# A four-layer graph network kernel: last blocks interleaved, indices ahead of the table store, output in chunks, and one product moved in layer 2

**Trace summary.** How to read it: one execution, slowest core, us unless ns; L and a number is a source line. 1 busy time by engine, 2 the same in 40 slices (tenths; PEclk the granted TensorE clock), 3 DMA queues, 4 the chain that set the end, 5 groups by cost and what they waited for, 6 DMA issues and landing times.

```text
span 4757.5 us, 116893 instructions
## 1 busy us (share of the span) xinstructions
PE 4166.3 (88%) x29963; PEld 2727.0 (57%) x29963; DVE 2767.3 (58%) x7953; ACT 2147.0 (45%) x4605; POOL 3280.4 (69%) x3346
## 2 busy tenths in 40 slices
PE   2899999999899999999799999999987888888883
PEld 1455555555455555555566666666665666666662
DVE  5344444444233333333466666666666888888886
ACT  2455555555355555555466666666651111111110
POOL 0777777777677777777566666666656777777770
PEclk7899999999898988899899999999998999999996
DMA  5555555555466666666555555555544555555552
GB/s 187 161 167 167 170 167 165 164 169 166 147 193 185 194 185 190 191 195 187 154 166 165 165 163 167 163 167 162 168 141 134 160 170 161 166 165 168 163 163 78
DMA packets 498849, 791.98 MB, mean 166 GB/s; under 512 B 157173, under 2 KB 366454, under 8 KB 498678
## 3 DMA queue, kind: packets, MB, share of 16 engines
q0 software_dynamic: 159936, 436.95, 32.7%
q1 hardware_dynamic: 199094, 181.07, 12.7%
q10 hardware_dynamic: 139776, 173.47, 11.1%
HBM read 636.96 MB, written 154.14 MB: 166 GB/s over the span
## 4 chain that ended last, share of the span: by engine, by line
PE 41%; issue 17%; POOL 14%; DVE 12%; DMA 9%; ACT 3%; DVEq 2%; SPq 1%; ACTq 0%; POOLq 0%
POOL rows L561 14%; DMA rows<-table,idx 5%; PE ps_sum L631 5%; PE ps_fold L652 4%; PE ps_edge L677 3%; PE ps_edge L688 3%; PE ps_edge L916 3%; PE ps_edge L697 3%; PE ps_edge L696 3%; PE ps_edge L695 3%; PE ps_edge L693 2%; PE ps_node L577 2%; DVE arena L1184 2%; DVE arena L1183 2%; PE ps_node L578 2%
## 5 line engine op out<-in xcount | busy, mean ns | idle before, releaser
L561 POOL DMA_INDIRECT rows<-table,idx x3332 | 3278.1, 984 | 1295.5 <-issue 1044.6
L1557 ACT COPY parts<-ps_sum 96x256 f32<-96x256 f32 (+1 forms) x1176 | 430.0, 366 | 1558.4 <-PE ps_sum L640 851.7
L631 PE MATMUL ps_sum<-rows,hot 128*32 128x256 f32 x4998 | 587.2, 411 | 77.6 <-DMA rows<-table,idx 52.6
L652 PEld LDWEIGHTS ps_fold<-stacked,parts 96*128 96x128 f32 x3528 | 474.4, 194 | 261.6 <-issue 214.5
L652 PE MATMUL ps_fold<-stacked,parts 96*128 96x32 f32 x3528 | 534.2, 275 | 68.5 <-DVE acc L1121 43.6
L677 PE MATMUL ps_edge<-arena,m_sums 128*128 128x384 f32 (+1 forms) x882 | 419.4, 587 | 78.0 <-DMA arena<-in_rbf 74.7
L1121 DVE TENSOR_TENSOR acc<-acc,ps_fold 128x64 f32 x882 | 191.9, 218 | 441.5 <-PE ps_fold L652 421.5
L1166 DVE SCALAR_TENSOR_TENSOR rows<-ps_edge,ew,rows 128x256 f32<-128x256 f32 x539 | 260.9, 484 | 318.3 <-PE ps_edge L697 279.7
L916 PE MATMUL ps_edge<-zeros,ident 128*128 128x512 bf16 x1470 | 437.9, 410 | 0.0
L1121 DVE TENSOR_TENSOR acc<-acc,ps_tp 128x64 f32 x294 | 65.3, 222 | 584.3 <-PE ps_tp L652 551.5
L1600 ACT ACTIVATE rows<-rows 128x768 f32<-128x768 f32 (+1 forms) x294 | 237.2, 807 | 323.2 <-DVE rows L1166 315.4
(11 more groups left out here) (205 smaller groups left out, 8214.6 us busy)
## 6 DMA issues: line engine op xcount, KB each, us to landing
r<-arena ACTq DMA_DIRECT2D x294, 192.0 KB
r_sb<-r SPq DMA_DIRECT2D x294, 192.0 KB
rows<-table,idx POOLq DMA_INDIRECT x3332
zg<-zg_stage ACTq DMA_DIRECT2D x98, 384.0 KB
early_sb<-zg SPq DMA_DIRECT2D x98, 384.0 KB, 4.4
arena<-in_raw SPq DMA_DIRECT2D x296, 96.0 KB
h_t_in<-h_t ACTq DMA_DIRECT2D x196, 128.0 KB
early_sb<-in_raw SPq DMA_DIRECT2D x196, 96.0 KB
```

Source lines behind the costliest of these rows:

```text
L561: pool.indirect_dma_start(rows[:, t, :], None, table[l], bass.IndirectOffsetOnAxis(ap=idx[:, t:t + 1], axis=0)).then_inc(rows_in[k], 16)
L631: mm = pe.matmul(part(j), hot[:, t0 + j, :], rows[:, t0 + j, :], start=True, stop=True, skip_group_check=True)
L652: mm = pe.matmul(fold_tile(l, k, nw)[:, c, :], parts[0:n * WIN, k % 2, c * P:(c + 1) * P], stacked[0:n * WIN, :], start=True, stop=True, s ...
L1557: act.copy(parts[0:n * WIN, k % 2, :], ps_parts[0:n * WIN, :]).then_inc(parts_out, 1)
```

**Timings so far.**

| what | value |
| --- | --- |
| median of three runs | 4753.52 us (4747.44 to 4762.37) |
| the profiled execution's own time | 4759.33 us |
| its span | 4757.5 us |
| TensorE matmul busy | 4166.3 us, 88% |
| GpSimd busy | 3280.4 us, 69% |
| VectorE busy | 2767.3 us, 58% |
| ScalarE busy | 2147.0 us, 45% |
| granted TensorE clock, mean | 0.929 |

**Reference program.**

```python
def reference(x, src, dst, ...):
    h = relu(layernorm(x))
    x = x + L0(h)        # segment_sum(edge_val * h[src], dst), two products, leaky relu, unit norm
    h = relu(layernorm(x))
    x = x + L1(h)        # relu(h @ W1.T + segment_sum((h @ W2.T)[src], dst))
    h = relu(layernorm(x))
    # L2
    e = relu(raw @ W_e1.T + b_e1) @ W_e2.T + b_e2
    edge_emb = (e * (clip(polarity) + 0.01)) @ W_le.T + b_le
    msg = relu(h[src] + edge_emb)
    aggr = segment_sum(msg, dst, n_nodes)
    x = x + relu(layernorm((h + aggr) @ W_g1.T + b_g1) * ln_g + ln_b) @ W_g2.T + b_g2
    h = relu(layernorm(x))
    # L3: per-edge weights of an MLP, tensor product, segment_sum, polynomial in each node,
    # then o0 is normalized by its mean and variance over all nodes, o1 by its mean square
    return x + L3(h)
```

**Modification.** There are five edits:

- In layer 2's TensorE program, the first product of the next iteration, `pe_a(i + 1, 0)`, goes ahead of `node(8)`, which multiplies the node block (`pe_node_a`).
- After a layer's loop, the late parts of block NB - 2 and the early parts of block NB - 1 are called by position, as in the loop, in place of one after the other.
- At the start of layer 2, the loads of the first indices are issued ahead of the wait for the table's last store and of three weight loads.
- `ve_final` runs its last seven operations on chunks of 14, 14, 14 and 7 of the 49 blocks in place of all 49 (`s1x` comes ahead of them).
- The output is written by one DMA for each chunk in place of one for all.

```diff
--- before.py
+++ after.py
@@ -72,6 +72,7 @@
     LAST = n_nodes - (NB - 1) * P
     NCOL = NB * P + WIN
     ALLWIN = NCOL // WIN
+    OUT_CHUNKS = [(b, min(14, NB - b)) for b in range(0, NB, 14)]
     CH = max(c for c in range(1, 8) if NB % c == 0)
 
     with ExitStack() as ctx:
@@ -481,14 +482,14 @@
         def sp_layer_2(sp):
             a, z = layer_its[2]
 
+            for half in range(2):
+                sp_indices(sp, half, 0, a)
             sp.wait_ge(table_out, 16 * 2 * NB + 16)
             for name in ("lin", "wb", "sc"):
                 sp.dma_start(W(name), io["weights"][WEIGHTS.index(name), :, :].rearrange("(c p) d -> p c d", p=P)).then_inc(s_w3, 16)
 
             for m in range(MB):
                 sp.wait_ge(r3_out[m], 32 * NI + 16)
-            for half in range(2):
-                sp_indices(sp, half, 0, a)
             sp_raw(sp, 0, KEPT)
             sp.wait_ge(zg_out, 2 * NI * 16 + 16)
             for j in range(2):
@@ -895,10 +896,10 @@
             pe_sum(pe, 2, it, 2, 0, 1)
             node(7)
 
+            pe_a(pe, i + 1, 0)
             node(8)
             node(9)
 
-            pe_a(pe, i + 1, 0)
             pe_z(pe, i, 5, (0,))
             pe_sum(pe, 2, it, 3, 0, 1)
             pe_z(pe, i, 5, (1,))
@@ -948,11 +949,12 @@
                     edges(eng, l, it, nw, among(it - (a + 1), it - (a + 2)), False)
                 if close:
                     close(eng, l)
+                last = among(NB - 1, NB - 2)
+                for p in range(2 * NG):
+                    last(p)
                 for position, part in parts:
                     if position >= 2 * NG:
-                        part(eng, l, NB - 2)
-                for _, part in parts:
-                    part(eng, l, NB - 1)
+                        part(eng, l, NB - 1)
             else:
                 with eng.Fori(a, z) as it:
                     edges(eng, l, it, nw, None, False)
@@ -1494,16 +1496,17 @@
             step("rstd", ve.reciprocal(fin[:, 6, 0:2 * C], fin[:, 5, 0:2 * C]))
             step("a0", ve.tensor_tensor(a0, fin[:, 6, 0:C], gam0, ALU.mult))
             step("s1", ve.tensor_tensor(s1, fin[:, 6, C:2 * C], gam1, ALU.mult))
-            step("n0", ve.tensor_tensor(o0, o0, a0.unsqueeze(1).broadcast_to([P, NB, C]), ALU.mult))
-            step("x0", ve.tensor_tensor(x_all[:, :, 0:C], x_all[:, :, 0:C], o0, ALU.add))
-            step("x0b", ve.tensor_tensor(x_all[:, :, 0:C], x_all[:, :, 0:C], bet0.unsqueeze(1).broadcast_to([P, NB, C]), ALU.add))
             step("s1x", ve.tensor_copy(fin[:, 7, 0:3 * C].rearrange("p (c x) -> p c x", x=3), s1.unsqueeze(2).broadcast_to([P, C, 3])))
-            o1a, o1b = o4[:, :, 0, C:P], o4[:, :, 1, :]
             sa, sb_ = fin[:, 7, 0:C], fin[:, 7, C:3 * C]
-            step("n1a", ve.tensor_tensor(o1a, o1a, sa.unsqueeze(1).broadcast_to([P, NB, C]), ALU.mult))
-            step("n1b", ve.tensor_tensor(o1b, o1b, sb_.unsqueeze(1).broadcast_to([P, NB, P]), ALU.mult))
-            step("x1a", ve.tensor_tensor(x_all[:, :, C:P], x_all[:, :, C:P], o1a, ALU.add))
-            step("x1b", ve.tensor_tensor(x_all[:, :, P:D], x_all[:, :, P:D], o1b, ALU.add))
+            for c, (b0, n) in enumerate(OUT_CHUNKS):
+                o, xs = o4[:, b0:b0 + n, :, :], x_all[:, b0:b0 + n, :]
+                step(f"n0_{c}", ve.tensor_tensor(o[:, :, 0, 0:C], o[:, :, 0, 0:C], a0.unsqueeze(1).broadcast_to([P, n, C]), ALU.mult))
+                step(f"x0_{c}", ve.tensor_tensor(xs[:, :, 0:C], xs[:, :, 0:C], o[:, :, 0, 0:C], ALU.add))
+                step(f"x0b_{c}", ve.tensor_tensor(xs[:, :, 0:C], xs[:, :, 0:C], bet0.unsqueeze(1).broadcast_to([P, n, C]), ALU.add))
+                step(f"n1a_{c}", ve.tensor_tensor(o[:, :, 0, C:P], o[:, :, 0, C:P], sa.unsqueeze(1).broadcast_to([P, n, C]), ALU.mult))
+                step(f"n1b_{c}", ve.tensor_tensor(o[:, :, 1, :], o[:, :, 1, :], sb_.unsqueeze(1).broadcast_to([P, n, P]), ALU.mult))
+                step(f"x1a_{c}", ve.tensor_tensor(xs[:, :, C:P], xs[:, :, C:P], o[:, :, 0, C:P], ALU.add))
+                step(f"x1b_{c}", ve.tensor_tensor(xs[:, :, P:D], xs[:, :, P:D], o[:, :, 1, :], ALU.add))
 
 
         def act_setup(act):
@@ -1819,8 +1822,8 @@
              "bc_mid", "bc_r2", "bc_lo"] + [f"rel{k}" for k in range(NG)] +
             ["rel_max", "rel_min", "over", "under", "early", "early_max"])}
         FIN = {n: i + 1 for i, n in enumerate(
-            ["mu", "centre", "square", "var_sum", "var_part", "nrm", "nrm_mean", "var_mean", "rstd", "a0", "s1", "n0", "x0",
-             "x0b", "s1x", "n1a", "n1b", "x1a", "x1b"])}
+            ["mu", "centre", "square", "var_sum", "var_part", "nrm", "nrm_mean", "var_mean", "rstd", "a0", "s1", "s1x"]
+            + [f"{name}_{c}" for c in range(len(OUT_CHUNKS)) for name in ("n0", "x0", "x0b", "n1a", "n1b", "x1a", "x1b")])}
         POLY = 11
 
         block = ctx.enter_context(nc.Block())
@@ -1861,9 +1864,10 @@
                 sp_layer_3(sp, nw)
 
             branch(sp, program)
-            sp.wait_ge(f_step, FIN["x1b"])
-            sp.dma_start(io["out"].rearrange("(b p) d -> p b d", p=P), x_all[:, :, :]).then_inc(s_out, 16)
-            sp.wait_ge(s_out, 16)
+            for c, (b0, n) in enumerate(OUT_CHUNKS):
+                sp.wait_ge(f_step, FIN[f"x1b_{c}"])
+                sp.dma_start(io["out"][b0 * P:(b0 + n) * P, :].rearrange("(b p) d -> p b d", p=P), x_all[:, b0:b0 + n, :]).then_inc(s_out, 16)
+            sp.wait_ge(s_out, 16 * len(OUT_CHUNKS))
 
         @block.gpsimd
         def _(pool):
```

**Forecast.** Four places were costed by their own limits, with layer 2's TensorE-VectorE-ScalarE loop taken as untouched. Savings of about 13, 4, 7 and near 0 us sum to 24 us, giving 4729 us, 8 times in 10 between 4697 and 4740.

**Effect.** The edit cost 0.52% of the run time.

The changed kernel takes 4780.78 us (4774.19 to 4783.19) against 4753.52 us before, both medians of five runs: it is slower, 1.0052 of before, 95% interval 1.0039 to 1.0065. The profiled execution of the changed kernel took 4774.19 us, with a span of 4772.4 us. Against the span of before, 4757.5 us, that is 14.9 us more.

| stretch | before | after | difference |
| --- | --- | --- | --- |
| start to the first weight load of layer 2 (it waits for layer 1's last table row) | 2308.0 | 2300.9 | -7.1 |
| from there to the second node block of layer 2 | 84.4 | 77.5 | -6.9 |
| 46 iterations of layer 2 | 1155.5 | 1204.3 | +48.8 |
| from there to the first gather of layer 3 | 40.9 | 34.3 | -6.6 |
| layer 3 to the first operation of the final scaling that waits for it | 1101.8 | 1100.3 | -1.5 |

The account below looks back on a forecast made before the run.

Parts of the forecast that it names:

- the moved product saves "near 0": Layer 2 loop: filling TensorE's 1.36 us wait at the node product returns as waiting elsewhere, so it saves near 0.
- The end: Final scaling and output: chunked output moves under VectorE's work, less about 3 us for extra small steps; saves about 13 us.
- The start of layer 2: Layer 2's first gathers: indices loaded early free them 5 us sooner, with GpSimd leading the chain; saves about 4 us.
- The last blocks: End of layer 2: interleaved order starts the last block some 7 us earlier, other layers hardly change; saves 7 us.
- The other side that was named: Layer 2 loop: raw features not landed delay the node product 0.8 us in 48 iterations, about 4768 us; slower had chance 0.03.

**Why the prediction was wrong.**

The prediction was 4729 us, 4697 to 4740, with a chance of 0.03 for slower. The kernel took 4780.78 us.

**The step that failed: the moved product saves "near 0".** The moved product is the first one of the next iteration, `pe_a(i + 1, 0)`, put ahead of the node product in layer 2. It cost 46.6 us, measured with this edit alone on the kernel before. The prediction held that TensorE would fill its wait of 1.36 us at the node product and get the same time back as a wait ahead of the fourth group's sum, since the loop runs from TensorE to VectorE (the messages), to ScalarE (relu, copy of the sums) and back. That part was borne out: the wait at the node product went to 0.51 us, the one ahead of the sum from 0.49 us to 1.46 us, and where the clock stays full the sum stands 6.38 us behind VectorE's `q_t` in both kernels. What failed is the conclusion that waiting of equal total costs equally. The prediction looked at the length of the waits and not at what the granted clock would make of their place. It was 1.00 all through the loop before, and this was not taken as something that could be lost.

**The main cause of the outcome is TensorE's granted clock in layer 2, which fell from 1.00 to 0.95.** At the end of the single long wait ahead of the fourth group's sum, or within 2 us behind it, the clock drops from 2.4 to 1.2 GHz in 28 of 46 iterations, and a pair of products takes 1.20 us in place of 0.68 us. An iteration with the full clock takes 25.1 us, as before the change; one with a fall takes 26.7 us (25 of them) or, where the fall lasts longer, 28.2 us (three). On average an iteration takes 26.18 us in place of 25.12 us, 48.8 us over 46 iterations. TensorE's waiting does not absorb any of it: in a pair of neighbouring iterations it was busy for 1.63 us longer where the clock fell, and the iteration was 1.63 us longer.

With the moved product alone on the kernel before, the time rose by 46.6 us (1.0095). With the moved order kept and four products of zeros put into that wait, the clock was 1.00 again, an iteration took 25.13 us and the kernel 4721.6 us, 0.9945 of before, although TensorE had more to do. With two such products at the node product instead, TensorE waited less in total than before the change (1.53 us against 1.85 us per iteration) and the clock still was 0.96 and the time 1.0061. Why the clock holds with the waiting of before and falls with that of the new order stays open beyond this: the sum of the waiting does not decide, and neither does the length of the longest wait alone. With a single product of zeros, which cut the wait ahead of the sum into pieces of 0.70 us and about 0.65 us, the clock still fell in six iterations of one trace, while one wait of 1.36 us at the node product, before the change, let it hold.

In the Trainium skill, the page "TensorE: Matmul & The Clock Gate", section "A second HAM failure mode: psum-queue depth-cycling", tells of a kernel in which frequent short idle times between groups of products let the clock swing between its two levels. This trace agrees in kind: the clock swings with no wait in the loop above 1.5 us. The kernel before waited almost as much in the same two places (1.85 us per iteration against 1.97 us) and kept 1.00, so short waits as such do not bring the fall.

**The terms that held.** With the product put back and the other edits kept, the kernel took 4720.82 us against 4747.47 us, a gain of 26.7 us where the prediction's sum was 24 us:

- The end: forecast 13 us, measured 11.8 us. The output was done 4.5 us behind the last VectorE operation (forecast 4.6 us) in place of 20.4 us, and the chunks cost VectorE 4.0 us (forecast 3 us).
- The start of layer 2: forecast 4 us. The first gather came 4.9 us sooner. Up to the second node block the gain was 4.9 us with the product put back and 6.9 us in the changed kernel; two traces with the start of before differ by 0.9 us over this stretch, so not all of that difference need have a cause.
- The last blocks: forecast 7 us, measured 6.6 us in the changed kernel and 7.3 us with the product put back, from `q_t` of the last node block that the loop works on to the first gather of layer 3.

**The other side that was named did not come about.** The prediction's strongest way to a slower kernel was raw features landing too late for the early product. In the changed kernel TensorE waited for them once in 900 us, for 0.3 us, and at another product. The size named, 4768 us, came near the outcome through a mechanism that has nothing to do with it.

**What to carry to other kernels.**

Where a wait belongs to a loop over several engines, as here, moving TensorE's work into it only moves the waiting on, and where it lands TensorE's clock may pay for it. Before such a move, read the granted clock of the stretch: a loop at 1.00 has something to lose. Here 1.36 us and 0.49 us of waiting in two places cost nothing, and 0.51 us and 1.46 us in the same two places cost 46.6 us. That the small products around the second place have a part is a guess. When a long wait can't be removed, some products of zeros in it can give back what the clock takes: here 1 us of useless work per iteration made the changed kernel 1.1% faster, as fast as with the product put back (0.9945 against 0.9946 of before), and no faster.

**What the runs showed of the hardware that was not expected.**

TensorE's clock can fall in a loop in which it is busy for 93% of the time and never waits longer than 1.5 us. It held at 1.00 with 1.85 us of waiting per iteration in two places (1.36 and 0.49 us) and fell to 0.96 with 1.53 us in one place. The step is steep: no product in that wait gave 26.18 us per iteration, one of 0.25 us (estimated) gave 25.32 us, four gave 25.13 us. And what a fall costs is paid in full: each of the short ones made its iteration about 1.6 us longer, with the rest of the iteration as before.
